# The router folded into the down projection and the residual table, and routing one step sooner

## Chip, cores, metric

One core of a Trainium2 chip. The metric is the device time of one execution in microseconds (us); lower is better. Float32 throughout.

## What is computed

A token tower with one layer, on x of 8 sequences of 2048 token ids (vocabulary 1250, width 128):

```python
h = pe[x]                                    # embedding
h = h + mlstm(layernorm(h))                  # up projection, causal conv of 4 taps, q, k, v, gates,
                                             # 8 heads, chunkwise state, skip, silu gate, down projection
xf = layernorm(h)                            # per token: (h - mean) / sqrt(var + eps)
logits = xf @ Wr.T + br                      # router, 8 experts
top2_prob, top2_idx = top_k(softmax(logits), 2)
e = gelu(xf @ W1[e] + b1[e]) @ W2[e] + b2[e] # the two chosen experts of a token, 128 -> 256 -> 128
h = h + sum over the two of top2_prob * e
```

## The kernel before

**Prologue.** The layer norm of an embedding row depends on the token id alone, so the kernel first makes two tables in HBM over the 1250 ids, in 10 tiles of 125: `table_x` (the first half of the up projection) and `table_po` (the embedding itself, 128 floats, used as the residual, and silu of the second half of the up projection, 256 floats). The table loop is lines 603 and 611 on TensorE (turn a tile, multiply it by `w_up`) and lines 939 and 942 on VectorE (copies out of PSUM). SP (SyncE) issues all weight loads ahead of it and the two table stores behind it (lines 473 and 476). GpSimd then gathers the rows of a step's tokens from the tables (line 1609).

**Mixer.** 32 steps; a step `st` (number `st.n`, 0 to 31) is a chunk of 128 tokens of a group of four sequences, the two groups alternating. Each engine's program is a function `slot(st)`, written out by hand and run for every step; engines meet only at semaphores. `slot(st)` works on several steps at once: it begins step `nx` = n+1 (conv, gates, factors), does the attention of step n, ends step `pv` = n-1 (gated output, down projection, residual), normalises step `pp` = n-2 and routes step `ppp` = n-3. The order on TensorE is: turn_x(nx) L628, wq and wk L644, turn_h and turn_og of pv L651 and L660, turn_k L671, project_vg(nx) L686, half of the scores L711, project_down(pv) L697, rank(ppp) L792, the other half of the scores, turn_gates(nx) L722, attend for sequences 0 to 3 (own L738, inter L752, update L761), with turn_factors L730 after sequence 1 and turn_xn(pp) L776 after sequence 2. route(pp) L784 stands within sequence 3, just ahead of its last `own(1)` (L738). The logits go to a PSUM bank, from which VectorE adds the bias (keep_logits L1103).

On VectorE the order is: conv(nx) L962, gate_output(pv) L969 and L974, weigh_k L988, gates of sequences 0 and 1 L981, find_top(ppp) L1110 to L1116, gates 2 and 3, choose(ppp) L1123 to L1136, ln_bias(pp) L1099, half of the score weights L1018, gate_s, add_residual(pv) L1000, place_rows(ppp) L1151, the other half of L1018, rows of the gates ending in row_stab(nx) L1034, the state's decay L993, and sum_heads for sequences 0 to 3 (inter L1051, osum L1057, state L1066), with place_tokens(ppp) and probabilities(ppp) after sequence 0 and keep_factors and row_moments after sequence 1. Just before osum of sequence 3 stand keep_logits(pp) and, in eight steps (n = 15 to 18, 27 to 30), a part of the expert schedule of a finished batch (L1174 to L1198). Then `normalise`: den L1072 to L1078 and h_tm L1081.

The decay matrix of step n+1 goes another way: SP writes row_stab to HBM (L482) and reads it back spread over the partitions (L485), GpSimd masks it (affine_select L1626, two instructions), and ScalarE takes the exponent (L1481). GpSimd's slot is: ln_rstd(pp) by power L1632, scatter of the normalised rows of step n-4 into the experts' regions (L1638, 8 DMAs), 4 gathers from table_po and 4 from table_x (L1609), then the mask of step n+1. ScalarE also makes xn (scale_xn, from h1 with scale and bias of the layer norm) and copies the turned xn out of PSUM (keep_xn L1502).

**Experts.** The 32 steps form three batches (12, 12 and 8 steps) with 56, 56 and 40 tiles of 256 rows each, one expert per tile; a tile is turned (L857), multiplied by w1 (L866), passed through gelu (L1559), multiplied by w2 (L873), and stored (L1564). The first tiles are interleaved by tile number `i` with what routing is left over from the last three steps, `last3`; from tile 24 (`PEELED`) on `move_slots` follows, and the tiles' expert and row come from the schedule in HBM. SP pads the last batch's regions (L497, 8 DMAs) in between its tile loads (L543). Then GpSimd fetches for each token the rows of its two experts (L1670, 256 DMAs), for a batch as soon as all its tiles are stored, and VectorE adds them to h1, weighted.

## Time and profile before

| | |
|---|---|
| median of 3 runs | 1783.4 us (1782.1 to 1783.61) |
| profiled execution, its own time | 1784.5 us |
| its span | 1782.5 us |
| busy, share of the span | TensorE 81%, VectorE 74%, GpSimd 52%, ScalarE 48% |
| first turn of x (mixer begins) | 53.5 us |
| wq of step 0, of step 31 | 76.3 us, 1274.0 us |
| stores of tile 0, of tile 55 | 1323.0 us, 1451.2 us |
| first and last fetch of expert rows | 1453.7 us, 1774.8 us |

Start times are from the timelines of the profiled execution, counted from the start of its span. A row of a timeline is: start in us, duration in us, engine, line, operation, output<-input with shapes, xcount where consecutive instructions of one kind are one row; in brackets the idle time before it and what ended that. PE is TensorE (its ends are modelled), DVE VectorE, ACT ScalarE, POOL GpSimd, SP SyncE; a q behind the name is a DMA issue. PEclk is the granted TensorE clock, 1.00 being full speed.

### The profile page before, as it was taken

The page shows a single profiled execution, that of the slowest core. Times are in us where ns is not written, and L with a number is a line of the kernel's source. Part 1 is how long each engine was busy: PE and PEld are TensorE (multiplying, and loading weights), DVE is VectorE, ACT ScalarE, POOL GpSimd, SP SyncE. Part 2 cuts the span into 40 slices and gives each one's busy share as a digit, 9 for nine tenths or more (in the row PEclk, how much of TensorE's full clock was granted, in tenths as well). Part 3 has the DMA queues.
Part 4 walks back from the last instruction along what each step waited for, and adds up shares of the span by engine and source line. Part 5 has one row for each costly group of instructions (what it writes and reads, how often), then busy time and mean ns, then how long its engine had stood idle before and what let it go on. Part 6 is the DMA issues. An engine that isn't in the chain of part 4 may idle for free. (4 is left out here: it accounts for less than half of the span.)

```text
span 1782.5 us, 33885 instructions
## 1 busy us (share of the span) xinstructions
PE 1449.3 (81%) x10581; PEld 1208.2 (68%) x10581; DVE 1322.8 (74%) x4284; ACT 849.2 (48%) x2175; POOL 929.7 (52%) x882
## 2 busy tenths in 40 slices
PE   3488989998989988889999999888889999998000
PEld 1277777777777776767777877666778899897000
DVE  5268888888888888888888888888866557776222
ACT  1256556666556665555666556555524344443000
POOL 0242346655456654445665456545533027777776
PEclk8689999999999999999999999999989999999555
DMA  2532242333332333433233332332434458787432
GB/s 81 165 110 91 84 143 97 104 112 118 131 108 100 105 124 102 131 121 106 100 105 122 107 139 96 104 119 99 106 92 132 136 165 238 228 235 209 134 100 81
DMA packets 151293, 221.96 MB, mean 125 GB/s; under 512 B 23847, under 2 KB 128333, under 8 KB 147021
## 3 DMA queue, kind: packets, MB, share of 16 engines
q1 hardware_dynamic: 98317, 123.80, 20.4%
q0 software_dynamic: 30912, 76.07, 14.9%
q10 hardware_dynamic: 21888, 19.93, 3.4%
q8 instruction: 87, 1.43, 0.3%
q14 instruction: 89, 0.73, 0.1%
HBM read 159.24 MB, written 60.48 MB: 123 GB/s over the span
## 5 line engine op out<-in xcount | busy, mean ns | idle before, releaser
L1626 POOL TENSOR_SCALAR_AFFINE_SELECT decay<-decay 128x2048 f32<-128x2048 f32 x64 | 126.9, 2001 | 456.5 <-DMA decay<-stab_dram 456.5
L1638 POOL DMA_INDIRECT slot_in<-xn,slot_i x256 | 271.4, 1060 | 118.9 <-issue 74.0
L1481 ACT ACTIVATE decay<-decay,cols 128x128 f32<-128x128 f32 x1024 | 308.6, 387 | 37.2 <-POOL decay L1626 37.2
L1670 POOL DMA_INDIRECT expert_rows<-slot_out,out_slots x256 | 244.4, 955 | 152.1 <-issue 77.4
L738 PE MATMUL bank<-v,decay 128*128 128x132 f32 x2048 | 287.7, 288 | 15.5 <-DVE decay L1018 15.5
L738 PEld LDWEIGHTS bank<-v,decay 128*128 128x128 f32 x2048 | 260.7, 198 | 21.1 <-DVE decay L1018 18.8
L1559 ACT ACTIVATE hidden<-bank,w_now 128x256 f32<-128x256 f32 x304 | 128.0, 471 | 188.9 <-PE bank L866 141.3
L1018 DVE TENSOR_TENSOR decay<-bank,decay 128x512 f32<-128x512 f32 x256 | 164.9, 685 | 51.5 <-ACT decay L1481 49.8
L866 PE MATMUL bank<-tile_xT,w_now 128*128 128x256 f32 x608 | 159.7, 385 | 7.7 <-DVE tile_xT L1310 7.1
L873 PE MATMUL bank<-w_all,hidden 128*128 x1216 | 162.7, 277 | 2.2 <-ACT hidden L1559 2.2
L1609 POOL DMA_INDIRECT x_rows<-table_x,ids_T x132 | 125.6, 951 | 71.3 <-issue 39.9
L873 PEld LDWEIGHTS bank<-w_all,hidden 128*128 128x128 f32 x1216 | 149.4, 194 | 3.0 <-issue 2.9
L686 PE MATMUL bank<-wvg,xm 128*128 128x272 f32 x512 | 130.6, 409 | 19.3 <-ACT xm L1455 17.5
L1609 POOL DMA_INDIRECT po_rows<-table_po,ids_T x128 | 125.7, 982 | 38.5 <-issue 38.3
L644 PE MATMUL bank<-xm,wq 128*128 128x512 f32 x256 | 127.6, 645 | 17.9 <-DVE osum L1057 17.9
L962 DVE SCALAR_TENSOR_TENSOR conv<-bank,taps,conv 128x512 f32<-128x512 f32 x192 | 129.4, 744 | 1.1
L686 PEld LDWEIGHTS bank<-wvg,xm 128*128 128x128 f32 x512 | 92.4, 193 | 51.6 <-ACT xm L1455 26.8
L711 PE MATMUL bank<-qT,kT 32*128 32x128 f32 x2048 | 115.4, 284 | 2.5 <-DVE decay L1018 1.9
L866 PEld LDWEIGHTS bank<-tile_xT,w_now 128*128 128x128 f32 x608 | 104.4, 192 | 18.6 <-DVE tile_xT L1310 9.5
L1066 DVE TENSOR_TENSOR state<-bank,state_d 32x66 f32<-32x66 f32 x512 | 112.8, 220 | 5.2
L644 PE MATMUL bank<-xm,wk 128*128 128x512 f32 x256 | 115.1, 592 | 0.0
L711 PEld LDWEIGHTS bank<-qT,kT 32*128 32x128 f32 x2048 | 102.7, 187 | 15.9 <-issue 11.9
(178 smaller groups left out, 2616.2 us busy)
## 6 DMA issues: line engine op xcount, KB each, us to landing
decay<-stab_dram SPq DMA_DIRECT2D x32, 2048.0 KB, 7.1
tile_rows<-slot_in SPq DMA_DIRECT2D x152, 128.0 KB
slot_out<-tile_out ACTq DMA_DIRECT2D x152, 128.0 KB
h<-h_sb SPq DMA_DIRECT2D x32, 256.0 KB, 2.5
h_again<-h SPq DMA_DIRECT2D x32, 256.0 KB, 3.7
out<-out_rows SPq DMA_DIRECT2D x32, 256.0 KB
slot_in<-xn,slot_i POOLq DMA_INDIRECT x256, 2.3
expert_rows<-slot_out,out_slots POOLq DMA_INDIRECT x256
```

The source lines that it names most:

```text
L644: last = T.matmul(SC[at + m][:, :], w[:, k, m * P:(m + 1) * P], xm[st.g][:, k, :], start=k == 0, stop=k == KT - 1)
L686: last = T.matmul(OX[b % 2][:, 0:INNER + 2 * NH], xm[st.g][:, k, b * L:(b + 1) * L], wvg[:, k, :], start=k == 0, stop=k == KT - 1)
L711: one = T.matmul(SC[r][:, b * L:(b + 1) * L], kT[rows, k, b * L:(b + 1) * L], qT[rows, k, b * L:(b + 1) * L], start=True, stop=True)
L738: last = T.matmul(o[:, k * HPK * E1:(k + 1) * HPK * E1], decay[st.g][:, b * NH + k * HPK + r, 0:L], v1[st.g][:, b, k, r, :, :].rearrange(" ...
L866: T.matmul(bank[1 + t.g + 2 * k][:, 0:TR], w1_now[t.n % AHEAD][:, k * P:(k + 1) * P], tile_xT[t.g][:, :], start=True, stop=True).then_inc( ...
L873: last = T.matmul(bank[6 + t.g][:, r * P:(r + 1) * P], hidden[t.g][:, k, r * P:(r + 1) * P], w2_all[:, bass.ds(e, 1), k * D:(k + 1) * D].r ...
L962: V.scalar_tensor_tensor(at, PJ[k][:, :].rearrange("p (b t) -> p b t", b=G), taps[:, k, TAPS - 1 - by:TAPS - by], at, ALU.mult, ALU.add).t ...
L1018: V.tensor_tensor(e, SC[r][:, :].rearrange("p (b t) -> p b t", b=G), e, ALU.mult).then_inc(sd_ready, 1)
L1481: last = A.activation(e, e, ACT.Exp, bias=cols[st.g][:, 0, b * NH + h:b * NH + h + 1])
L1609: Q.indirect_dma_start(out=rows[st.g][:, b, :], out_offset=None, in_=table[:, :], in_offset=bass.IndirectOffsetOnAxis(ap=ids_T[:, st.c, at ...
L1638: Q.indirect_dma_start(out=slot_in[:, :], out_offset=bass.IndirectOffsetOnAxis(ap=slot_i[st.g][:, j:j + 1], axis=0), in_=xn[st.g][:, j % G ...
L1670: Q.indirect_dma_start(out=expert_rows[st.n % AHEAD][:, j, :], out_offset=None, in_=slot_out[0:rows, :], in_offset=bass.IndirectOffsetOnAx ...
```

## The change

The router matrix `wr` (128 x 8) is centred on the chip: a matmul with a matrix of ones sums its columns, and VectorE takes a 128th of the sum off each entry (`wr_centred`). A row h times `wr_centred` is then (h - mean) times `wr`, so logits = rstd * (h1 @ wr_centred) + br. Since h1 = residual row + y @ wd, the eight unscaled logits are made where the two parts are made: `table_po` gets eight more columns per id (the embedding row times `wr_centred`; a row is 392 floats in place of 384), and `wd` gets eight more columns (`wd @ wr_centred`). h1 in SBUF is 136 wide. Gone are turn_xn, route, keep_xn and the tile xnT; keep_logits multiplies by ln_rstd and adds the bias, both from SBUF, and stands just ahead of find_top.

project_down writes 136 columns per sequence: three sequences in the bank PJ[0], the fourth in OX[1]; so it also waits for gates and v of the step begun in the same slot, add_residual is two instructions, and attend waits for h1 ahead of its first `inter`. find_top, choose, place, rank and probabilities in slot n are for step n-2 in place of n-3, and GpSimd scatters step n-3 in place of n-4. Schedule parts come at n = 14 to 17 and 26 to 29. Behind the mixer two steps are left to route in place of three, `PEELED` is 16 in place of 24, scale_xn of step 30 comes ahead of the tiles and that of step 31 at tile 6, and ScalarE's two table loads at tile 10 in place of 18. In the prologue SP loads wr and wd as third and fourth; the table loop on TensorE has one more matmul per tile.

```diff
-    PO = D + INNER
+    DE = D + NE
+    PO = DE + INNER
...
+            sp.dma_start(wr[:, :], w_r).then_inc(router_in, 16)
+            sp.dma_start(wd[:, :, 0:D], w_down.rearrange("(k p) n -> p k n", p=P)).then_inc(router_in, 16)
             sp.dma_start(ids_i[:, :], x.rearrange("b (c t) -> (b c) t", t=L)).then_inc(ids_in, 16)
-            for dst, src in ((wq, w_q), (wk, w_k), (wd, w_down)):
+            for dst, src in ((wq, w_q), (wk, w_k)):
...
+            sp.wait_ge(trouter_kept, 1)
...
+                    pe_.wait_ge(router_in, 32)
+                    pe_.wait_ge(ones_ready, 1)
+                    T.matmul(bank[5][:, 0:NE], ones_pp[:, :], wr[:, :], start=True, stop=True).then_inc(router_summed, 1)
                     pe_.wait_ge(wup_in, 16)
+                    pe_.wait_ge(router_centred, 1)
                     continue
                 pe_.wait_ge(emb_T_kept, t)
                 if t >= 3:
                     pe_.wait_ge(tx_kept, t - 2)
                     pe_.wait_ge(tog_kept, t - 2)
+                T.matmul(bank[4][0:VR, (t - 1) * NE:t * NE], emb_nT[:, (t - 1) % 2, :], wr_centred[:, :], start=True, stop=True)
                 T.matmul(bank[2 + (t - 1) % 2][0:VR, :], emb_nT[:, (t - 1) % 2, :], wup[:, :], start=True, stop=True).then_inc(up_done, 1)
 
+            for k in range(KT):
+                last = T.transpose(bank[6][:, k * P:(k + 1) * P], wd[:, k, 0:D], ident[:, :])
+            last.then_inc(down_T, 1)
+            pe_.wait_ge(down_T_kept, 1)
+            for k in range(KT):
+                last = T.matmul(bank[5][:, k * NE:(k + 1) * NE], wd_T[:, k, :], wr_centred[:, :], start=True, stop=True)
+            last.then_inc(down_router, 1)
...
+                    if st.n < NSTEP - 2:
+                        wait(pe_, gates_biased, G, st.next.next, G)
+                        wait(pe_, v_kept, G, st.next.next, G)
                 else:
                     wait(pe_, state_kept, G, st, 3)
                 for b in range(G):
+                    to = PJ[0][:, b * DE:(b + 1) * DE] if b < G - 1 else OX[1][:, 0:DE]
                     for k in range(KT):
-                        last = T.matmul(PJ[0][:, b * D:(b + 1) * D], y[:, k, b * L:(b + 1) * L], wd[:, k, :], start=k == 0, stop=k == KT - 1)
+                        last = T.matmul(to, y[:, k, b * L:(b + 1) * L], wd[:, k, :], start=k == 0, stop=k == KT - 1)
                 last.then_inc(down_proj, 1)
...
+                if b == 0:
+                    wait(pe_, h1_summed, 1, st.prev, 1)
...
-                if between is not None:
-                    between()
                 own(1).then_inc(heads_out, 1)
 
-            def turn_xn(st, factors=None, to=SC[3]):
-
-                wait(pe_, xn_ready, 1, st, 1)
-                if factors is not None:
-                    wait(pe_, cols_kept, 1, factors, 1)
-                for b in range(G):
-                    last = T.transpose(to[:, b * L:(b + 1) * L], xn[st.g][:, b, :], ident[:, :])
-                last.then_inc(xn_T, 1)
-
-            def route(st):
-                wait(pe_, xn_T_kept, 1, st, 1)
-                if not (isinstance(st.c, int) and st.n >= 2 * NC - 3):
-                    wait(pe_, row_steps, 5, st.next.next.next, 1)
-                for b in range(G):
-                    last = T.matmul(PJ[1][:, b * NE:(b + 1) * NE], xnT[:, b * L:(b + 1) * L], wr[:, :], start=True, stop=True)
-                last.then_inc(logits_out, 1)
-
             def rank(st):
 
                 wait(pe_, onehot_ready, 1, st, 1)
-                if not (isinstance(st.c, int) and st.n >= 2 * NC - 3):
-                    wait(pe_, k_tm_kept, 2, st.next.next.next, 2)
+                if st.n < NSTEP - 2:
...
-                if ppp.exists:
-                    rank(ppp)
-                    if ends_batch(ppp):
-                        totals(ppp)
+                if pp.exists:
+                    rank(pp)
+                    if ends_batch(pp):
+                        totals(pp)
                 score(st, 1)
-                if ppp.exists and ends_batch(ppp):
-                    pe_.wait_ge(total_kept, batch_of(ppp) + 1)
+                if pp.exists and ends_batch(pp):
...
-                if pp.exists:
-                    turn_xn(pp, None if is_last(st) else nx)
-                attend(st, 3, lambda: route(pp) if pp.exists else None)
+                attend(st, 3)
...
-                    rank(last3[0])
-                if i == 4:
-                    wait(pe_, place_steps, 4, last3[0], 1)
-                    turn_xn(last3[1], to=PJ[1])
+                    rank(LAST.prev)
                 if i == 6:
-                    route(last3[1])
-                if i == 9:
-                    wait(pe_, top_steps, 4, last3[1], 1)
-                    rank(last3[1])
-                if i == 12:
-                    wait(pe_, place_steps, 4, last3[1], 1)
-                    turn_xn(last3[2], to=PJ[1])
-                if i == 14:
-                    route(last3[2])
-                if i == 17:
-                    wait(pe_, top_steps, 4, last3[2], 1)
-                    rank(last3[2])
-                    totals(last3[2])
+                    wait(pe_, place_steps, 4, LAST.prev, 1)
+                    rank(LAST)
+                    totals(LAST)
...
+            V.memset(ones_pp[:, :], 1.0).then_inc(ones_ready, 1)
...
+            dve.wait_ge(router_summed, 1)
+            V.scalar_tensor_tensor(wr_centred[:, :], bank[5][:, 0:NE], -1.0 / D, wr[:, :], ALU.mult, ALU.add).then_inc(router_centred, 1)
...
+            V.tensor_tensor(tpo_sb[:, :, D:DE], bank[4][0:VR, 0:VT * NE].rearrange("p (t e) -> p t e", e=NE),
+                            spread[:, :].unsqueeze(2).broadcast_to([VR, VT, NE]), ALU.mult).then_inc(trouter_kept, 1)
+            dve.wait_ge(down_T, 1)
+            V.tensor_copy(wd_T[:, :, :], bank[6][:, 0:KT * P].rearrange("p (k n) -> p k n", k=KT)).then_inc(down_T_kept, 1)
+            dve.wait_ge(down_router, 1)
+            V.tensor_copy(wd[:, :, D:DE], bank[5][:, 0:KT * NE].rearrange("p (k e) -> p k e", k=KT)).then_inc(down_router_kept, 1)
...
-                V.tensor_tensor(h1_sb[st.g][:, :, :], PJ[0][:, :].rearrange("p (b d) -> p b d", b=G), po_rows[st.g][:, :, 0:D], ALU.add).then_inc(h1_summed, 1)
...
+                V.tensor_tensor(h1_sb[st.g][:, 0:G - 1, :], PJ[0][:, 0:(G - 1) * DE].rearrange("p (b d) -> p b d", b=G - 1), po_rows[st.g][:, 0:G - 1, 0:DE], ALU.add)
+                V.tensor_tensor(h1_sb[st.g][:, G - 1, :], OX[1][:, 0:DE], po_rows[st.g][:, G - 1, 0:DE], ALU.add).then_inc(h1_summed, 1)
...
-                wait(dve, logits_out, 1, st, 1)
-                V.tensor_tensor(logits[:, :, :], PJ[1][:, 0:G * NE].rearrange("p (b e) -> p b e", b=G), brb[:, :].unsqueeze(1).broadcast_to([P, G, NE]), ALU.add).then_inc(top_steps, 1)
+                wait(dve, ln_scaled, 1, st, 1)
+                V.tensor_tensor(logits[:, :, :], h1_sb[st.g][:, :, D:DE], ln_rstd[:, :].unsqueeze(2).broadcast_to([P, G, NE]), ALU.mult).then_inc(logits_scaled, 1)
+                wait(dve, logits_scaled, 1, st, 1)
+                V.tensor_tensor(logits[:, :, :], logits[:, :, :], brb[:, :].unsqueeze(1).broadcast_to([P, G, NE]), ALU.add).then_inc(top_steps, 1)
...
-                    part = st.n - 2 * CUTS[b + 1] - 3
+                    part = st.n - 2 * CUTS[b + 1] - 2
...
-                    find_top(ppp)
+                if pp.exists:
+                    keep_logits(pp)
+                    find_top(pp)
                 if not is_last(st):
                     bias_gates(nx, (2, 3))
-                if ppp.exists:
-                    choose(ppp)
+                if pp.exists:
+                    choose(pp)
...
-                def between():
-                    if pp.exists:
-                        keep_logits(pp)
-                    parts(st)
-                sum_heads(st, 3, between)
+                sum_heads(st, 3, lambda: parts(st))
...
-            last3 = (LAST.prev.prev, LAST.prev, LAST)
-            find_top(last3[0])
+            keep_logits(LAST.prev)
+            find_top(LAST.prev)
             gate_output(LAST)
-            choose(last3[0])
+            choose(LAST.prev)
+            normalise_rows(LAST.prev)
             add_residual(LAST)
 
             def keep_tile(t):
@@ -1379,38 +1375,27 @@
                 if i:
                     bias_expert(tile(i - 1), e[i - 1])
                 if i == 1:
-                    place_rows(last3[0])
+                    place_rows(LAST.prev)
                 if i == 2:
-                    place_tokens(last3[0])
-                    probabilities(last3[0])
-                    normalise_rows(last3[1])
                     row_moments(LAST)
+                if i == 3:
+                    place_tokens(LAST.prev)
+                if i == 4:
+                    keep_logits(LAST)
+                    find_top(LAST)
+                if i == 5:
+                    choose(LAST)
+                    normalise_rows(LAST)
                 if i == 7:
-                    keep_logits(last3[1])
-                    find_top(last3[1])
+                    place_rows(LAST)
                 if i == 8:
-                    choose(last3[1])
-                if i == 10:
-                    place_rows(last3[1])
-                    normalise_rows(last3[2])
-                if i == 11:
-                    place_tokens(last3[1])
-                if i == 15:
-                    keep_logits(last3[2])
-                    find_top(last3[2])
-                if i == 16:
-                    choose(last3[2])
-                if i == 18:
-                    place_rows(last3[2])
-                if i == 19:
-                    place_tokens(last3[2])
-                    schedule(NB - 1, 0)
-                if i == 20:
-                    probabilities(last3[1])
-                    probabilities(last3[2])
-                    schedule(NB - 1, 1)
-                if i in (21, 22):
-                    schedule(NB - 1, i - 19)
+                    place_tokens(LAST)
+                if 9 <= i < 13:
+                    schedule(NB - 1, i - 9)
+                if i == 13:
+                    probabilities(LAST.prev)
+                if i == 14:
+                    probabilities(LAST)
...
-            def keep_xn(st, out_of=SC[3]):
-                wait(act, xn_T, 1, st, 1)
-                wait(act, logits_out, 1, st.prev, 1)
-                A.activation(xnT[:, :], out_of[:, :], ACT.Copy).then_inc(xn_T_kept, 1)
...
-            exp_top(LAST.prev.prev)
+            scale_xn(LAST.prev)
+            exp_top(LAST.prev)
...
-                if i == 3:
-                    scale_xn(LAST.prev)
-                if i == 11:
+                if i == 6:
                     scale_xn(LAST)
-                if i == 5:
-                    keep_xn(LAST.prev, PJ[1])
-                if i == 13:
-                    keep_xn(LAST, PJ[1])
-                if i == 18:
+                if i == 10:
                     A.preload_act_table_set("natural_log_exp_and_others")
-                    exp_top(LAST.prev)
...
-                if ppp.exists and ppp.prev.exists:
-                    scatter_rows(ppp.prev)
+                if pp.exists and pp.prev.exists:
+                    scatter_rows(pp.prev)
                 gather_po(st)
                 if not is_last(st):
                     gather_x(st.after)
                     mask(st.next)
-                else:
-                    scatter_rows(ppp)
```

## Rows read from the trace of the kernel before

**Rows 1.** Timeline of GpSimd, first and last of 256 fetches.
```profile
1453.71 1.00 POOL L1670 DMA_INDIRECT expert_rows<-slot_out,out_slots  x1 [74.41 <-DMA slot_out<-tile_out]
...
1774.81 0.95 POOL L1670 DMA_INDIRECT expert_rows<-slot_out,out_slots  x1 [0.30 <-issue]
```

**Rows 2.** Timeline of ScalarE's DMA queue: stores of tiles 0, 23, 35 and 55.
```profile
1322.99 0.34 ACTq L1564 DMA_DIRECT2D slot_out<-tile_out  x1
...
1380.89 0.33 ACTq L1564 DMA_DIRECT2D slot_out<-tile_out  x1
...
1411.65 0.33 ACTq L1564 DMA_DIRECT2D slot_out<-tile_out  x1
...
1451.20 0.33 ACTq L1564 DMA_DIRECT2D slot_out<-tile_out  x1
```

**Rows 3.** Waits of VectorE: line, releaser: us in total, times, longest.
```profile
DVE osum L1057 <- PE bank L738: 19.6, 24, 1.0
```

**Rows 4.** Timeline of VectorE in mixer steps 1, 6, 13, 14 and 26.
```profile
156.00 1.90 DVE L1074 TENSOR_TENSOR den<-den,cols 128x32 f32<-128x32 f32 x1
...
345.12 0.22 DVE L1072 SCALAR_TENSOR_TENSOR den<-osum 128x32 f32<-128x32 f32 x1
...
609.60 0.19 DVE L1074 TENSOR_TENSOR den<-den,cols 128x32 f32<-128x32 f32 x1
...
633.94 0.27 DVE L1034 TENSOR_TENSOR row_stab<-row_b,row_m 32x128 f32<-32x128 f32 x1
...
645.10 0.43 DVE L1057 TENSOR_TENSOR osum<-bank,inter 128x264 f32<-128x264 f32 x1 [0.81 <-PE bank L738]
...
646.40 0.53 DVE L1072 SCALAR_TENSOR_TENSOR den<-osum 128x32 f32<-128x32 f32 x1
...
1108.99 1.52 DVE L1072 SCALAR_TENSOR_TENSOR den<-osum 128x32 f32<-128x32 f32 x1
```

**Rows 5.** Timeline of GpSimd: the masks in steps 1 and 14.
```profile
153.90 3.96 POOL L1626 TENSOR_SCALAR_AFFINE_SELECT decay<-decay 128x2048 f32<-128x2048 f32 x2 [21.36 <-DMA decay<-stab_dram]
...
642.90 3.97 POOL L1626 TENSOR_SCALAR_AFFINE_SELECT decay<-decay 128x2048 f32<-128x2048 f32 x2 [11.30 <-DMA decay<-stab_dram]
```

**Rows 6.** Timeline of TensorE in the mixer, the last row among the tiles.
```profile
204.48 4.01 PE L686 MATMUL bank<-wvg,xm 128*128 128x272 f32 x16 [1.47 <-ACT xm L1455]
...
643.04 0.95 PE L784 MATMUL bank<-wr,xnT 128*128 128x8 f32 x8
643.85 1.15 PE L738 MATMUL bank<-v,decay 128*128 128x132 f32 x8
...
661.40 2.05 PE L697 MATMUL bank<-wd,y 128*128 128x128 f32 x16
...
728.16 3.67 PE L644 MATMUL bank<-xm,wq 128*128 128x512 f32 x8 [3.01 <-DVE osum L1057]
...
1192.32 6.56 PE L644 MATMUL bank<-xm,wq 128*128 128x512 f32 x8 [3.27 <-DVE osum L1057]
...
1396.93 0.69 PE L857 MATMUL bank<-ident,tile_rows 128*128 128x128 f32 x2 [3.55 <-DMA tile_rows<-slot_in]
```

**Rows 7.** Timeline of VectorE in step 14's slot after the scores: waits on ScalarE.
```profile
660.28 0.17 DVE L981 TENSOR_TENSOR gates<-bank,gbias 128x16 f32<-128x16 f32 x1 [0.51 <-ACT v L1462]
...
668.42 0.69 DVE L1018 TENSOR_TENSOR decay<-bank,decay 128x512 f32<-128x512 f32 x1 [1.17 <-ACT decay L1481]
```

**Rows 8.** Windows: from:to, length, busy us (instructions) per engine, PEclk, DMA share, GB/s.
```profile
1192.40:1198.60 6.20, 6.20 (x8) 2.60 (x9) 5.90 (x15) 2.49 (x8) 5.08 (x5) 0.54 0.10 32
...
1397.00:1401.00 4.00, 4.00 (x15) 3.53 (x16) 1.22 (x4) 0.47 (x1) 0.00 (x0) 0.50 0.27 80
```

**Rows 9.** Timeline of TensorE in the prologue.
```profile
22.80 1.02 PE L611 MATMUL bank<-wup,emb_nT 128*125 128x512 f32 x2
...
23.87 0.67 PE L611 MATMUL bank<-wup,emb_nT 128*125 128x512 f32 x1
...
53.50 1.94 PE L628 MATMUL bank<-ident,x_rows 128*128 128x128 f32 x8 [23.32 <-DMA x_rows<-table_x,ids_T]
```

More of the change, by code:

```diff
@@ L148, in build @@
         wr = sb("wr", [P, NE])
+        wr_centred = sb("wr_centred", [P, NE])
+        wd_T = sb("wd_T", [P, KT, P])
         brb = sb("brb", [P, NE])
@@ L168, in build @@
         ident = sb("ident", [P, P])
-        h1_sb = [sb(f"h1_sb{g}", [P, G, D]) for g in range(2)]
+        h1_sb = [sb(f"h1_sb{g}", [P, G, DE]) for g in range(2)]
         ln_stats = sb("ln_stats", [P, G, 6])
@@ L293, in build @@
         weights_in = sem("weights_in")
+        router_in = sem("router_in")
+        ones_ready = sem("ones_ready")
+        router_summed = sem("router_summed")
+        router_centred = sem("router_centred")
+        down_T = sem("down_T")
+        down_T_kept = sem("down_T_kept")
+        down_router = sem("down_router")
+        down_router_kept = sem("down_router_kept")
+        trouter_kept = sem("trouter_kept")
         pe_in = sem("pe_in")
@@ L624, in turn_x @@
                         wait(pe_, row_steps, 5, st.prev, 1)
-                        if st.prev.exists and st.prev.prev.exists and st.prev.prev.prev.exists:
-                            wait(pe_, top_steps, 4, st.prev.prev.prev.prev, 1)
                     for b in range(G):
@@ L640, in project_qk @@
                         wait(pe_, cols_kept, 1, st, 1)
-                        if st.prev.exists and st.prev.prev.exists:
-                            wait(pe_, xn_T_kept, 1, st.prev.prev.prev, 1)
                     for k in range(KT):
@@ L717, in turn_gates @@
                 wait(pe_, k_tm_kept, 2, st.prev, 2)
-                ranked = st.prev.prev.prev if st.prev.exists and st.prev.prev.exists else st.prev
-                if ranked.exists:
-                    wait(pe_, place_steps, 4, ranked.prev, 1)
+                if st.prev.exists and st.prev.prev.exists:
+                    wait(pe_, place_steps, 4, st.prev.prev.prev, 1)
                 for j in range(2):
@@ L756, in attend @@
                     wait(pe_, k_tm_kept, 2, st, 2)
-                    wait(pe_, h1_summed, 1, st.prev, 1)
                 if b >= 2:
@@ L848, in _ @@
             project_down(LAST, True)
-            wait(pe_, top_steps, 4, LAST.prev.prev, 1)
             pe_.wait_ge(schedule_in, 16 * (NB - 1))
@@ L1537, in slot @@
                     exp_rows(nx)
-                if pp.exists:
-                    keep_xn(pp)
             first = Step(0, 0)
```

49 lines of the change are left out of this document (21 added, 28 removed).

## The prediction

> **What bounds the kernel now.** I read the profile from its end backwards. The last thing that runs without a gap is GpSimd's fetch of expert rows: 256 gathers, one every 1.25 us, from 1453.7 to 1775.8, and the first of them waited 74.41 us for a store of tile_out [rows 1]. That store is the one of expert tile 55, the last of batch 0, issued at 1451.20 [rows 2]. Nothing after it sets the end: end = store of tile 55 + 331 us. So a gain has to arrive before tile 55 is stored, and three stretches come before that: the prologue, the 32 mixer steps, and 56 tiles.
>
> The tiles: from the store of tile 0 to that of tile 55 are 128.2 us. The last 20 of them take 1.977 each ((1451.20 - 1411.65) / 20), so 55 would take 108.7; the excess is 19.5. Of it 12.4 lie up to tile 23 (57.9 against 45.5) and 7.0 between tiles 23 and 35 [rows 2].
>
> The mixer: in the list of waits VectorE's osum waits 19.6 us, 24 times, for TensorE's line 738 [rows 3]. That is the wait which the change shortens: turn_xn and route stand in front of just that matmul. The question is what VectorE meets once it no longer waits there. The timeline of a step answers it [rows 4]: osum of the fourth sequence has waited 0.81 us when it starts at 645.10; the state follows; den (line 1072) starts at 646.40 and lasts 0.53, though the same instruction lasts 0.22 in another step (345.12) and 1.52 in a third (1108.99). GpSimd's mask runs from 642.90 to 646.87 [rows 5], and den ends at 646.93. I compared den and mask in the 20 steps with no schedule work (n = 3 to 14 and 19 to 26): wherever den lasts over 0.3 us, it ends 0.07 us after the mask. At n=1 den got through between the mask's two instructions, and then its successor at 156.00 lasted 1.90, to 157.90 [rows 4]; that mask ended at 157.86 [rows 5]. So the mixer's beat is a loop without TensorE's last matmul: row_stab ends at 634.21 (633.94 + 0.27) [rows 4], SP writes it out and reads it back, the mask has waited 11.30 us for that DMA and ends at 646.87, 12.66 after row_stab [rows 5]; den's successor starts 0.1 after the mask, and from such a start to the next row_stab's end are 24.6 (609.60 to 634.21) [rows 4]. 12.66 + 0.1 + 24.6 = 37.4, the length of a step.
>
> **A rule beside it.** The Trainium skill, page "SBUF — State Buffer", section "Who interferes with whom", says that a VectorE instruction with two SBUF inputs and a GpSimd instruction that reads SBUF contend for a shared pair of ports, which the earlier one holds for its whole instruction. That speaks against the change's gain in the mixer: by the rule an earlier VectorE only stands longer at the lock and gains near 0, where the list of waits alone would allow 19.6. The rows on den agree with the rule.
>
> **Mixer, regular steps: -2.2.** TensorE loses route (0.81, from 643.04 to the next matmul at 643.85) and turn_xn [rows 6]. VectorE's wait of 0.81 disappears, and its arrival at den moves from 12.2 after row_stab (646.40 - 634.21) to about 11.4. The mask's second half starts 10.7 after row_stab (642.90 + 1.98 - 634.21), so den now starts under that half and still waits to 646.9: no gain in such a step. There is one only where den lasts 0.22 now (n = 6, 8, 21: there a loop through TensorE is as long, I take 0.3 to 0.5 each, 1.3 in all), and where the mask is so late that den slips between its halves and spares its own 0.22 (four steps like 1108.99, 0.9). Bounds 0 and -5.
>
> What is added there: keep_logits is two small VectorE instructions, about 0.42 together (estimated from den's length of 0.22 when it is free), ahead of find_top, while gates of the fourth sequence has waited 0.51 for ScalarE's v [rows 7]: covered, with 0.09 to spare; uncovered it would cost 0.42 x 30 = 13. add_residual in two pieces costs some 0.2 more, ahead of a wait of 1.17 for decay [rows 7]. project_down writes 136 columns for 128, about 0.1 more on TensorE, and now also waits for gates and v of the next step; it started at 661.40 [rows 6] where gates had ended at 660.45 [rows 7]. Behind it in TensorE's queue stand rank and the second half of the scores; I cost that wait at nothing, with 0.9 to spare. Attending the first sequence waits for add_residual earlier in its order, by a few matmuls. ScalarE loses keep_xn, which is late for nothing. Routing one step sooner changes which step's rows GpSimd scatters in a slot, not how many.
>
> **Mixer, the clock: +6.** TensorE idles longer with less work. In the eight steps with schedule parts (n = 15 to 18 and 27 to 30; after the change 14 to 17 and 26 to 29) VectorE's schedule instructions stand under the mask, osum comes late, and wq waits for it: 3.01 us at 728.16, and then wq took 3.67; but 3.27 at 1192.32, and then it took 6.56 [rows 6], at a granted clock of 0.54 [rows 8], almost all at the lower of the two levels. One such drop costs up to 2.9. TensorE will arrive about 1.3 earlier and idle that much longer; one or two more of the eight fall: **+3** (bounds -2, and +8 for three at the full price). The same holds before vg: its waits for xm lie between 0 and 1.47 now and grow by up to 0.98. After 1.47 at 204.48 it took 4.01 [rows 6], its usual length, so up to there the trace shows no drop; some five to eight steps will pass 1.5. vg stands on the loop (xm, vg, v, gates, row_stab); half of a drop like that at wq, 1.5, twice: **+3**, bounds 0 and +10.
>
> **Prologue: +2.6.** The table loop follows TensorE at 1.07 per vocabulary tile (22.80 to 23.87) [rows 9]. A router matmul of eight columns per tile: route's four are 0.81 [rows 6], so 0.20, times 10 = 2.0. The first up projection now also waits for wr_centred, one matmul and one VectorE instruction behind emb_n: 0.6. table_x goes out that much later, and the first turn of x at 53.50 has waited 23.32 for rows gathered from it [rows 9], so all of it shows. Bounds 2.0 and 3.5. Turning wd, its two matmuls and the three VectorE copies come behind the loop, under that wait of 23.32. On SP's queue wr and wd move ahead of ids, wq and wk, whose readers come behind the loop too.
>
> **Last step and start of the tiles: -0.5.** The wait at osum is gone and the last den stands under no mask, about -1.1; keep_logits and the split add, uncovered there, are +0.6. ScalarE's scale_xn moves ahead of the tiles and shares that time with its table load; I take it as hidden.
>
> **Tiles: -6.** Up to tile 23 the routing leftovers of three steps stand among VectorE's tile work, afterwards those of two. One step's share is a third of 12.4, and of the other two turn_xn, route and keep_xn go; the table loads of ScalarE stay. Half of 12.4: -6, bounds -3 and -9. The 7.0 stay: TensorE waits 3.55 for tile_rows [rows 6], whose load stands behind padding DMAs on SP's queue, and then runs at 0.50 of the clock [rows 8]; the pattern only comes eight tiles sooner, still ahead of tile 55.
>
> **Sum.** The profiled execution took 1784.5 (span 1782.5): +2.6 - 2.2 + 6 - 0.5 - 6 = -0.1. The median of the runs, 1783.4, is 1.1 below it, so the forecast is 1784.4 - 1.1 = **1783.3**.
>
> **Rivals.**
> First, the osum wait is the bound after all, and den ends with the mask by chance. For it: 19.6 us in the list of waits [rows 3]. Against it: den's lengths between 0.22 and 1.52 [rows 4]. It gives 1783.4 + 2.6 - 0.5 - 6 - 19.6 = 1760. Chance 0.06.
> Second, slower, by the granted clock: TensorE's longer idles push the steps with parts (+8) and vg (+5) to the lower level: 1783.4 + 2.6 - 2.2 + 13 - 0.5 - 6 = 1790. It ends above 1787 from two or three more drops than I took. For it: 3.27, then 6.56. Against it: 3.01, then 3.67, and 1.47, then 4.01 [rows 6]. Chance 0.25; a keep_logits that is not covered would end there too.
> Third, faster: no stretch falls to the lower level that doesn't now, and the tiles give 9: 1783.4 + 2.6 - 3 - 0.5 - 9 = 1773.5; between that and the forecast I count what ends below 1780. Chance 0.19.
> Last, the forecast: within 0.2% (3.6 us, about what a measurement of this kernel can tell from no change), 0.50.
> The range, 1775 to 1791.5, takes in most of the second and third; the first and the far ends are left out, 0.2 together. Faster 0.06 + 0.19 = 0.25, same 0.50, slower 0.25.
>
> **What would show it.** Right: den lasts 1.0 to 1.5 in regular steps and ends with the mask; a step is 37.3 as before; osum's wait is gone from the list; tile stores 0 and 55 are about 122 apart; the first turn of x comes at about 56. Wrong: steps of 36.5 (the mask does not hold den); vg or wq at 5 us or more in more steps than now; gates waiting behind keep_logits; TensorE's stall for tile_rows grown.

## The result

The changed kernel takes 1767.2 us (median of 5 runs, 1763.9 to 1773.2) against 1782.1 for the kernel before (5 runs, 1777.8 to 1783.6): ratio 0.9921, 95% interval 0.9901 to 0.9942, so about 14 us faster by the ratio. In a later set of runs the same pair gave 0.9926 (0.9901 to 0.9950). The forecast was 1783.3, no change, and the range ended at 1775.0: the time lies below it.

### The profile page after: what moved, and what is told of

Same layout as the page of the kernel before. It is cut to its first block and busy times, and to the rows that moved or that the text cites. A ratio compares the mean times of both kernels' runs of the same rounds, so it can differ in the third digit from the quotient of the medians.

```text
span 1767.2 us, 33092 instructions
## 1 busy us (share of the span) xinstructions
PE 1397.2 (79%) x10225; PEld 1152.4 (65%) x10225; DVE 1344.2 (76%) x4352; ACT 829.1 (47%) x2143; POOL 929.7 (53%) x882
## 5 line engine op out<-in xcount | busy, mean ns | idle before, releaser
L760 PE MATMUL bank<-v,decay 128*128 128x132 f32 x2048 | 270.8, 281 | 27.3 <-DVE decay L1016 27.2
L760 PEld LDWEIGHTS bank<-v,decay 128*128 128x128 f32 x2048 | 247.7, 191 | 35.0 <-DVE decay L1016 33.0
L1424 ACT ACTIVATE conv<-bank,taps 128x512 f32<-128x512 f32 x64 | 40.8, 688 | 298.9 <-PE bank L649 298.8
L1580 POOL DMA_INDIRECT x_rows<-table_x,ids_T x132 | 125.6, 952 | 73.1 <-issue 39.9
L705 PE MATMUL bank<-wvg,xm 128*128 128x272 f32 x512 | 130.3, 408 | 29.9 <-ACT xm L1440 28.9
L663 PE MATMUL bank<-xm,wq 128*128 128x512 f32 x256 | 130.2, 656 | 20.4 <-DVE osum L1055 20.4
```

Of the source, the lines that this page charges most:

```text
L663: last = T.matmul(SC[at + m][:, :], w[:, k, m * P:(m + 1) * P], xm[st.g][:, k, :], start=k == 0, stop=k == KT - 1)
L705: last = T.matmul(OX[b % 2][:, 0:INNER + 2 * NH], xm[st.g][:, k, b * L:(b + 1) * L], wvg[:, k, :], start=k == 0, stop=k == KT - 1)
L760: last = T.matmul(o[:, k * HPK * E1:(k + 1) * HPK * E1], decay[st.g][:, b * NH + k * HPK + r, 0:L], v1[st.g][:, b, k, r, :, :].rearrange(" ...
L1580: Q.indirect_dma_start(out=rows[st.g][:, b, :], out_offset=None, in_=table[:, :], in_offset=bass.IndirectOffsetOnAxis(ap=ids_T[:, st.c, at ...
```

## The profile after

The profiled execution of the changed kernel took 1768.94, its span is 1767.2. GpSimd's fetch of expert rows, first and last:

```profile
1436.18 0.99 POOL L1638 DMA_INDIRECT expert_rows<-slot_out,out_slots  x1 [94.29 <-DMA slot_out<-tile_out]
...
1759.56 0.95 POOL L1638 DMA_INDIRECT expert_rows<-slot_out,out_slots  x1 [0.30 <-issue]
```

ScalarE's DMA queue, stores of tiles 0, 23, 35 and 55, as in [rows 2]:

```profile
1313.65 0.34 ACTq L1542 DMA_DIRECT2D slot_out<-tile_out  x1
...
1370.45 0.33 ACTq L1542 DMA_DIRECT2D slot_out<-tile_out  x1
...
1394.18 0.33 ACTq L1542 DMA_DIRECT2D slot_out<-tile_out  x1
...
1433.73 0.33 ACTq L1542 DMA_DIRECT2D slot_out<-tile_out  x1
```

The end is still the store of tile 55 and a fetch without gaps. From tile 0 to tile 55 are 120.1 us where they were 128.2; tile 55 is stored 17.5 sooner, and the rest takes 333.4 in place of 331.3.

The list of VectorE's waits (line, releaser: us in total, times, longest) has lost the wait of [rows 3] almost wholly:

```profile
DVE osum L1055 <- PE bank L760: 2.5, 3, 1.0
```

VectorE's timeline in steps 4 and 13 of the changed kernel (den is now lines 1070 and 1072, row_stab line 1032):

```profile
267.71 0.22 DVE L1070 SCALAR_TENSOR_TENSOR den<-osum 128x32 f32<-128x32 f32 x1
267.96 1.88 DVE L1072 TENSOR_TENSOR den<-den,cols 128x32 f32<-128x32 f32 x1
...
594.12 0.27 DVE L1032 TENSOR_TENSOR row_stab<-row_b,row_m 32x128 f32<-32x128 f32 x1
...
605.73 1.46 DVE L1070 SCALAR_TENSOR_TENSOR den<-osum 128x32 f32<-128x32 f32 x1
607.22 0.19 DVE L1072 TENSOR_TENSOR den<-den,cols 128x32 f32<-128x32 f32 x1
```

GpSimd's masks in the same two steps:

```profile
265.81 3.99 POOL L1597 TENSOR_SCALAR_AFFINE_SELECT decay<-decay 128x2048 f32<-128x2048 f32 x2 [11.98 <-DMA decay<-stab_dram]
...
603.15 3.96 POOL L1597 TENSOR_SCALAR_AFFINE_SELECT decay<-decay 128x2048 f32<-128x2048 f32 x2 [11.30 <-DMA decay<-stab_dram]
```

In step 13 den arrives 11.34 after the end of row_stab (it was 12.19 in step 14 of [rows 4]), lasts 1.46, and ends 0.08 after the mask (607.19 to 607.11). In step 4 den slips between the mask's halves and its successor lasts 1.88, to 269.84, with the mask ending at 269.80.

TensorE's timeline: table loop, first turn of x, vg after its longest wait from step 2 on, wq of a step with schedule parts, the stall for tile rows:

```profile
22.68 1.10 PE L627 MATMUL bank<-wup,emb_nT 128*125 128x512 f32 x2
...
54.95 1.94 PE L649 MATMUL bank<-ident,x_rows 128*128 128x128 f32 x8 [21.75 <-DMA x_rows<-table_x,ids_T]
...
316.06 4.01 PE L705 MATMUL bank<-wvg,xm 128*128 128x272 f32 x16 [1.47 <-ACT xm L1440]
...
644.96 5.37 PE L663 MATMUL bank<-xm,wq 128*128 128x512 f32 x8 [2.45 <-DVE osum L1055]
...
1364.66 0.44 PE L859 MATMUL bank<-ident,tile_rows 128*128 128x128 f32 x2 [3.60 <-DMA tile_rows<-slot_in]
```

Granted clock (the column before the last two) in two of these places, columns as in [rows 8]; a value between 0.5 and 1 is a stretch with both levels in it:

```profile
644.90:649.90 5.00, 4.94 (x8) 2.19 (x9) 4.68 (x14) 2.27 (x7) 3.88 (x5) 0.66 0.14 43
1364.70:1369.00 4.30, 4.30 (x21) 3.73 (x22) 1.84 (x6) 0.95 (x2) 0.00 (x0) 0.68 0.31 97
```

keep_logits in VectorE's timeline, between the gates, as in [rows 7]:

```profile
618.34 0.17 DVE L978 TENSOR_TENSOR gates<-bank,gbias 128x16 f32<-128x16 f32 x1 [0.70 <-ACT v L1447]
618.43 0.18 DVE L1101 TENSOR_TENSOR logits<-h_sb,ln_rstd 128x32 f32<-128x32 f32 x1
618.65 0.19 DVE L1103 TENSOR_TENSOR logits<-logits,brb 128x32 f32<-128x32 f32 x1
...
620.06 0.37 DVE L978 TENSOR_TENSOR gates<-bank,gbias 128x16 f32<-128x16 f32 x2
```

Its two instructions take the place of the wait of 0.51: gates 2 and 3 now run back to back, without a wait.

Where the time went, stage by stage. Two traces of each kernel are at hand (the second of each comes from the runs below), since single steps differ from one execution to the next; the numbers are means of the two, from the ends of row_stab and the tile stores. "row_stab n" is the row_stab that VectorE makes in slot n:

| stretch | before | changed | difference | forecast |
|---|---|---|---|---|
| start to row_stab of step 1 | 145.9 | 146.5 | +0.6 | +2.6 |
| row_stab 1 to 14, and 19 to 26 (20 regular steps) | 753.5 | 752.1 | -1.4 | -2.2, and +3 for vg |
| row_stab 14 to 19, and 26 to 30 (steps with schedule parts) | 362.1 | 357.5 | -4.6 | +3 |
| row_stab 30 to store of tile 0 | 60.7 | 61.1 | +0.4 | -0.5 |
| stores of tiles 0 to 55 | 128.2 | 120.0 | -8.2 | -6 |
| store of tile 55 to the end | 331.6 | 333.2 | +1.6 | 0 |
| sum | 1782.0 | 1770.4 | -11.6 | -0.1 |

The sum is 2 to 3 us short of the 14 of the runs: both traced executions of the changed kernel took about 2 us more than the median of their set (1768.9 to 1767.2, and 1775.4 to 1773.3).

## The experiments

Two theories. **M**: a regular step is the loop row_stab, SP's write and read, mask, den, and TensorE's time is not in it. **P**: TensorE's freed time made the mixer faster.

**TensorE's work put back.**

```diff
+                filled = pp.exists and not is_last(st)
+                if filled:
+                    fill_turn(nx)      # 4 transposes of ident into SC[3]
-                attend(st, 3)
+                attend(st, 3, (lambda: fill_route(nx)) if filled else None)   # 4 matmuls of 8 columns
```

> The changed kernel with TensorE's removed work put back as work on constants: four transposes ahead of the attention of the fourth sequence and four matmuls of eight columns ahead of its last matmul, in the 29 steps that have a successor and two predecessors; results of these go unused. Theory M (a regular step is the loop row_stab, SP's write and read, mask, den, and TensorE's time is not in it): regular steps stay within 0.3 us of the changed kernel's 37.4, den gets shorter by about 0.8 in most steps and osum waits about 0.8 again; total 0 to 4 us above the changed kernel, 1767 to 1771. Rival P (the mixer's 10 us came from TensorE's freed time): total 10 to 13 above it, 1777 to 1780.

1774.7 us with the kernel before at 1787.0 in the same set: ratio 0.9938 (0.9918 to 0.9958), some 2 to 3 us above the changed kernel's 0.9921 and 0.9926. P, with its 10 to 13, falls for the mixer as a whole; what TensorE's work does in the steps with schedule parts comes further down. VectorE's timeline and, below it, GpSimd's mask in step 12 of this kernel:

```profile
611.03 0.43 DVE L1070 TENSOR_TENSOR osum<-bank,inter 128x264 f32<-128x264 f32 x1 [0.84 <-PE bank L770]
...
612.34 0.66 DVE L1085 SCALAR_TENSOR_TENSOR den<-osum 128x32 f32<-128x32 f32 x1
```

```profile
608.97 3.96 POOL L1612 TENSOR_SCALAR_AFFINE_SELECT decay<-decay 128x2048 f32<-128x2048 f32 x2 [11.29 <-DMA decay<-stab_dram]
```

osum waits again, 21.6 us in its list of waits, and den still ends with the mask. In the 20 regular steps the new waits are 15.0 us and den with its successor is 7.4 shorter; the masks, which end 0.37 later on average, make up the rest. In the 17 plainest steps (n = 3 to 13 without 8, and 19 to 25) a step is 37.89 on average, 0.40 longer than the changed kernel's 37.49 and more than the 0.3 expected (37.79 in the second trace of the changed kernel), but the masks also end later: 13.22 after row_stab in place of 12.85. A step less that span is 24.67 and 24.64 (24.74 and 24.71 in the two traces of the kernel before): the mask's lateness carries the difference, not TensorE.

**The fold alone**, with routing as late as before:

```diff
+                if ppp.exists:
+                    find_top(ppp)
+                if not is_last(st):
+                    bias_gates(nx, (2, 3))
+                if ppp.exists:
+                    choose(ppp)
                 if pp.exists:
                     keep_logits(pp)
-                    find_top(pp)
-                if not is_last(st):
-                    bias_gates(nx, (2, 3))
-                if pp.exists:
-                    choose(pp)
-                if pp.exists:
                     normalise_rows(pp)
...
-        PEELED = 16
+        PEELED = 24
```

> The fold alone: logits from the wider tables, but routing as late as before (step n-3 in slot n, three steps left over beside the tiles, schedule parts at n = 15 to 18 and 27 to 30, 24 tiles before the slots are moved). Theory M with tiles counted apart: the mixer is within 3 us of the changed kernel's, the stores of tiles 0 and 55 lie 126 to 128 us apart as before where the changed kernel has 120; total 1773 to 1777. Rival S (routing sooner also made the eight steps with schedule parts shorter): the mixer is 7 longer as well, total 1780 to 1783. Rival P predicts no more than 1777 either, since TensorE's work is gone here too.

1782.4 with before at 1787.0: 0.9971 (0.9957 to 0.9985). So the fold gives about 5 us and routing sooner about 9 (0.9971 to 0.9921). The total is the one of rival S; theory M with the tiles alone, 1773 to 1777, missed. Tiles 0 to 55 took 125.7, 5.6 more than the changed kernel's, and the mixer, from row_stab of step 1 to that of step 30, 1114.5 against 1107.5 and 1111.7 in two traces of the changed kernel: 3 to 7 longer, as S has it. In the profiled execution the last slot is 6 longer too, where TensorE ran almost all of wq at its lower level (granted clock 0.54 from 1272.8 to 1279.5):

```profile
1272.80 6.71 PE L663 MATMUL bank<-xm,wq 128*128 128x512 f32 x8 [3.30 <-DVE osum L1061]
```

**A shorter mask.** If M holds, bringing the mask's end forward must shorten steps, in the kernel before only down to TensorE's loop.

```diff
-                sp.dma_start(decay[...], stab_dram[st.g].partition_broadcast(P)).then_inc(decay_in[st.g], 16)
+                for j, half_in in ((0, decay_in), (1, decay_in2)):
+                    rows = slice(j * GH // 2, (j + 1) * GH // 2)
+                    sp.dma_start(decay[st.g][:, rows, :]..., stab_dram[st.g, ...].partition_broadcast(P)).then_inc(half_in[st.g], 16)
...
                 for j in range(2):
+                    if j:
+                        wait_dma(pool, decay_in2, st)
```

> The changed kernel with the load of the decay matrix split into two DMAs of 16 rows each, each with its own semaphore, so that GpSimd masks the first half while the second is under way. Theory M: the mask ends 1.5 to 2 us sooner after row_stab, and steps fall until another loop holds them (TensorE to y, or the sum of VectorE's work), I estimate 36.4 from the rows of TensorE's loop: about 1 us in each of some 28 steps, total 1735 to 1748. Rival P (TensorE's or VectorE's own work holds the steps): less than 4 us, 1763 to 1771.

> The same split in the kernel before. Theory M: the loop through TensorE's last matmul of the step (with turn_xn and route in it) is 37.3, nearly as long as the mask's loop of 37.5, so little can be gained: 3 to 8 us, total 1774 to 1780, and so the change is worth 30 or more under the split where it is 15 without it. Rival P (the mask never held the steps): 0 to 2 gained, and the change is worth the same 15 under the split.

The changed kernel: 1746.7 (0.9774, 0.9750 to 0.9799). The kernel before: 1757.9 (0.9843, 0.9821 to 0.9865), far below the 1774 to 1780 that M had been read to allow, and the change is worth 12 us under the split, not 30. Its regular steps stopped where M says: 37.31 to 37.33 in 13 of the 17 plainest. (The changed kernel's with two parts are 36.96 in the middle, but 37.36 on average, since three of them take 38.3 to 39.9.) What had been left out is the steps with schedule parts: that stretch fell to 344.7 from 365.3 and 358.9 in the two traces of the kernel before, and with it 14 to 20 of some 29 us. VectorE's schedule instructions stand under the mask too, so an earlier mask frees them, and no wq in that stretch took longer than 4.5 us any more. With four parts:

> The changed kernel with the load of the decay matrix and the mask in four parts of 8 rows, each masked as it lands. By theory M the mask ends up to 1 us sooner than with two parts (10.6 us after row_stab there), and steps fall from 36.9 towards TensorE's loop of some 36.4: total 5 to 12 below the two halves' 1746.7, 1735 to 1742. If issuing four DMAs costs SP and the queue as much as the mask saves: 1744 to 1752.

> The kernel before with the load of the decay matrix and the mask in four parts. Theory M: with two parts its regular steps already stand at TensorE's loop, 37.32, so four parts give at most 2 us more in the steps with schedule parts: 1752 to 1758 where two parts gave 1757.9; against the changed kernel's 1733.3 with four parts the change is then worth 19 to 25 us, more than the 14 it is worth under the long mask. Rival P (TensorE's removed work is not on any loop): four parts gain as much here as in the changed kernel, about 13, to 1743 to 1748, and the change is worth 10 to 14.

The changed kernel took 1733.3 (0.9692, 0.9665 to 0.9719), the kernel before 1750.6 (0.9799, 0.9786 to 0.9813). VectorE in step 13 of the kernel before with four parts, row_stab, the fourth osum with its wait for TensorE, den and the next row_stab:

```profile
588.30 0.27 DVE L1039 TENSOR_TENSOR row_stab<-row_b,row_m 32x128 f32<-32x128 f32 x1
...
599.46 0.43 DVE L1062 TENSOR_TENSOR osum<-bank,inter 128x264 f32<-128x264 f32 x1 [0.65 <-PE bank L743]
...
600.76 0.21 DVE L1077 SCALAR_TENSOR_TENSOR den<-osum 128x32 f32<-128x32 f32 x1
...
625.62 0.27 DVE L1039 TENSOR_TENSOR row_stab<-row_b,row_m 32x128 f32<-32x128 f32 x1
```

The last part of its mask, which ends 1.7 before den starts:

```profile
598.00 1.09 POOL L1633 TENSOR_SCALAR_AFFINE_SELECT decay<-decay 128x1024 f32<-128x1024 f32 x1 [0.15 <-DMA decay<-stab_dram]
```

And row_stab, den and the next row_stab of the changed kernel with four parts:

```profile
583.80 0.27 DVE L1037 TENSOR_TENSOR row_stab<-row_b,row_m 32x128 f32<-32x128 f32 x1
...
595.91 0.22 DVE L1075 SCALAR_TENSOR_TENSOR den<-osum 128x32 f32<-128x32 f32 x1
...
620.79 0.27 DVE L1037 TENSOR_TENSOR row_stab<-row_b,row_m 32x128 f32<-32x128 f32 x1
```

The first step is 37.32, now the loop through TensorE, as 16 of the 17 plainest are (37.31 to 37.33), and the second 36.99 (36.79 on average). So the removed work of TensorE does count once the mask is out of the way: the 20 regular steps take 745.5 and 735.6, 10 us apart where the two traces of each kernel with the whole mask are 1.4 apart. By the ratios the change is worth 0.9799 - 0.9692 = 0.0107, 19 us, with four parts, 12 with two, 14 with one; the intervals of these three overlap, so it is the steps that show it and not the totals. The changed kernel with four parts is the fastest of all, 3% below the kernel before.

**The steps with schedule parts.** SP issues eight padding DMAs in slots 16 and 28, right behind the load of the decay matrix. Before, the mask after them meets part 1 of the schedule; now, with the parts a step sooner, part 2. Theory **D**: that place decides. Rival **C**: executions differ by chance. Edits of one line each (late_pads_late has the first two):

```diff
-                    part = st.n - 2 * CUTS[b + 1] - 2
+                    part = st.n - 2 * CUTS[b + 1] - 3          # parts_late, late_pads_late
...
-                    if st.n == 2 * CUTS[b + 1] + 4:            # padding DMAs
+                    if st.n == 2 * CUTS[b + 1] + 5:            # late_pads_late, before_pads_late
+                    if st.n == 2 * CUTS[b + 1] + 3:            # pads_early
```

> The changed kernel once more, to stand beside the three others of this call on the same chip. The stretch looked at is the sum of two: from row_stab of step 14 to that of step 19, and of step 26 to that of step 30, which hold the schedule parts; it was 365.3 us in the kernel before, 358.2 in the changed one, 364.5 in the fold alone. Theory D (the place of the parts against SP's padding DMAs of slots 16 and 28 decides): 356 to 360 again. Rival C (landing times of the decay load and the clock's level differ from one execution to the next by as much): anywhere from 354 to 366.

> The changed kernel with the schedule parts a step later, at n = 15 to 18 and 27 to 30 as before, and nothing else; then the padding DMAs of slots 16 and 28 fall on part 1 again. Theory D: the stretch is 363 to 366, total 4 to 8 us above the changed kernel. Rival C: no order, total within 3 of the changed kernel.

> As parts_late, with the padding DMAs issued a slot later too (17 and 29), so that they fall on part 2 as in the changed kernel. Theory D: the stretch is back at 357 to 360, total within 2 of the changed kernel. Rival C: no difference from parts_late beyond 3 us either way.

> The changed kernel with the padding DMAs a slot earlier (15 and 27), so that they fall on part 1 as in the kernel before, with the parts left at 14 to 17 and 26 to 29. Theory D: the stretch is 361 to 366, total 3 to 7 above the changed kernel. Rival C: total within 3 of it.

> The kernel before once more, for a second trace of it. The stretch (row_stab of step 14 to 19 plus 26 to 30) was 365.3 us. Theory D (padding DMAs on part 1): 362 to 367 again. Rival C (chance between executions): anywhere from 354 to 366.

> The kernel before with SP's padding DMAs a slot later (17 and 29 in place of 16 and 28), so that they fall on part 2 of the schedule in place of part 1, and nothing else. Theory D: the stretch falls from 365 to 356 to 360 and the total by 4 to 8 us, so that the place of the parts alone is about half of the change's gain. Rival C: total within 3 of the kernel before.

| kernel | padding falls on | ratio to before | stretch | of it wq's time over 3.66 | rest |
|---|---|---|---|---|---|
| before (two traces) | part 1 | 1, 0.9993 | 365.3, 358.9 | 9.7, 3.3 | 355.6, 355.6 |
| before_pads_late | part 2 | 0.9980 (0.9963 to 0.9997) | 357.8 | 4.8 | 353.0 |
| pe_refilled | part 2 | 0.9938 | 355.1 | 3.0 | 352.1 |
| fold_only | part 1 | 0.9971 | 364.5 | 13.4 | 351.1 |
| parts_late | part 1 | 0.9951 (0.9934 to 0.9968) | 362.0 | 11.4 | 350.6 |
| pads_early | part 1 | 0.9957 (0.9938 to 0.9976) | 363.0 | 10.9 | 352.1 |
| changed (two traces) | part 2 | 0.9921, 0.9926 | 358.2, 356.8 | 10.3, 8.1 | 347.9, 348.7 |
| late_pads_late | part 2 | 0.9948 (0.9931 to 0.9966) | 357.3 | 9.2 | 348.1 |

("wq's time" sums, over the calls above 4.5 us in the stretch, what they take over 3.66. Where the parts come late, part 3 of the second batch lies behind the stretch; that part lengthens a step little, slot 17 of the changed kernel takes 37.15.) Neither theory holds alone. The stretch as a whole doesn't follow D: before_again has 358.9 with the padding on part 1, against 362 to 367 expected, and the totals don't separate either: moving the padding in the kernel before gave 2 to 4 us (medians 1787.4 and 1785.2, ratio 0.9980) where 4 to 8 were expected, and late_pads_late, which D puts level with the changed kernel, stands 0.0022 above it, with intervals that overlap. But with wq's drops to the lower level taken out, the stretches of the ten traces fit a sum of three effects: the padding on part 2 is worth 3 us (355.6 to 352.6, and 351.3 to 348.2), TensorE's removed work 4.4 (355.6 to 351.3, and 352.6 to 348.2), and the drops cost 5.3 more without that work (10.5 on average against 5.2). This sum was found after the runs, from one or two traces of each kernel; no total confirms it. Why the padding matters is in the rows of late_pads_late, step 17, mask and VectorE:

```profile
764.12 3.97 POOL L1597 TENSOR_SCALAR_AFFINE_SELECT decay<-decay 128x2048 f32<-128x2048 f32 x2 [16.93 <-DMA decay<-stab_dram]
```

```profile
764.27 1.88 DVE L1196 TENSOR_TENSOR shift_by<-shift 128x7 f32<-128x7 f32 x1
766.07 0.15 DVE L1198 TENSOR_REDUCE tile_shift<-past_by 128x1 f32<-128x8 f32 x1
766.14 0.41 DVE L1055 TENSOR_TENSOR osum<-bank,inter 128x264 f32<-128x264 f32 x1
```

The decay load behind which the padding stands lands about 1 us later than those of the steps beside it. Under part 2 the mask then comes so late that VectorE is held by its first half only and osum starts at 766.14, 1.95 before the mask ends (768.09); in parts_late, with part 1 there, osum starts with the mask's end, 13.93 after row_stab. Where the 4.4 comes from can be followed one step further. In the nine steps of this stretch the mask ends 13.6 after row_stab in the kernel before and 12.9 in the changed one, while in regular steps the two are alike (12.9). Nearly all of that lies between the issue of the decay load and its landing: 7.6 to 8.0 us on average over the nine steps in each of the four traces with TensorE's work, 7.2 to 7.4 in each of the six without it; the 0.46 between the two groups makes 4.1 in nine steps. Why the load lands sooner is not shown; no run took that apart.

## Why the prediction was wrong

**What bounds: right.** The fetch and tile 55, and the mask's loop in regular steps. These fell by 1.4 where 2.2 was forecast, and the bounds 0 and -5 hold it. Between the two profiled executions 14.6 us of osum's waits went there, and den with its successor grew from 12.8 us over their free lengths to 25.7. A step less the mask's span after row_stab is 24.6 to 24.8 in all ten traces without a split mask. I had taken n = 6, 8 and 21 for the steps where a loop through TensorE is as long; in the profiled execution it is seven of the 20, at 37.32 to 37.33 (n = 5, 6, 12, 13, 21, 23 and 25), and n = 8, at 37.90, is not one. The first rival (osum's wait, 1760) falls with pe_refilled. The third rival's 1773.5 came nearest to the result, but by luck: its condition, that no stretch falls to the lower level that didn't before, was not met. The rule of the Trainium skill, page "SBUF — State Buffer", section "Who interferes with whom", holds in the rows: den and its successor, with two SBUF inputs, end 0.04 to 0.08 after the mask in steps 4 and 13. The same section counts tensor_scalar among those that can enter a two-port mode and so contend; the trace agrees. In step 15 of the changed kernel, with the mask running from 681.02 to 684.98, VectorE's timeline has a TENSOR_SCALAR of 8 columns that lasts 2.05, where the same instruction for the last batch, among the tiles and under no mask, takes 0.22:

```profile
682.96 2.05 DVE L1185 TENSOR_SCALAR past<-tiles_end,tile_f 128x8 f32<-128x8 f32 x1
...
1334.68 0.22 DVE L1185 TENSOR_SCALAR past<-tiles_end,tile_f 128x8 f32<-128x8 f32 x1
```

**The step that failed: "Mixer, the clock", in the steps with schedule parts.** I put +3 there and measured -4.6, a miss of 7.6. The clock's cost came about as forecast: wq took longer than 4.5 us, partly or wholly at the lower level, in 5 to 7 of 31 steps in each of the six traces without TensorE's work, and in 1 to 5 of the four traces with it. That is +5.3 on average over the ten, and +2.7 (9.2 against 6.5) in the two traces of each kernel that the -4.6 comes from; between single traces it swings by 6. Its reason was not the forecast one, a wait longer by 1.3 each time: wq's waits for osum are 20.4 us in 10 in the changed kernel and 17.9 in 8 before, the longest 3.5 and 3.3, and wq fell after 1.91 at one place and not after 3.01 at another. What I had not put into the sum at all were two gains, 4.4 and 3.0: I took the time from row_stab to osum in those steps as fixed by a mask that the change leaves alone, and didn't follow the moved parts past the padding DMAs on SP's queue. With them, 2.7 - 4.4 - 3.0 = -4.7. The size of each gain rests on the sum above, and the cause of the 4.4 stays open.

**vg: +3, one drop in two executions.** Its waits for xm grew, from 17.5 us in all to 28.9 in the two profiled executions, but from step 2 on none passed 1.47, where I had some reach 2.4. In the profiled execution of the changed kernel it took 4.01 in each of those steps. In the second trace one fell, after a wait of only 1.15, at a granted clock of 0.57:

```profile
1079.31 6.86 PE L705 MATMUL bank<-wvg,xm 128*128 128x272 f32 x16 [1.15 <-ACT xm L1440]
```

That is 2.85 over 4.01, 1.4 in the mean of the two, and it lies in the regular steps of the table, whose -1.4 holds it. The same happened in late_pads_late (5.59) and, with TensorE's work still there, in before_pads_late (5.62 after 1.36), so the change's part in it is not shown.

**Tiles: -6, measured -8.2**, within the bounds -3 and -9. The leftovers shrank from 12.4 to 5.6 (56.8 from tile 0 to 23, less 45.5 and the stall's 5.7, which now lies there), and the stall from 7.0 to 5.7.

**Prologue: +2.6.** The table loop takes 1.19 per tile where it took 1.07, so a router matmul costs 0.12 there and not route's 0.20. The first turn of x comes 1.5 and 2.0 later in the two pairs of traces; 0.6 is left by row_stab of step 1.

**Fetch: 0, measured +1.6.** 256 gathers took 323 us in place of 321, with no gap; it wasn't studied.

**The range** ended at 1775.0, and even all lower bounds together (+2.0, -5, -2, 0, -0.5, -9) give only 1783.4 - 14.5 = 1768.9, since that of the parts was -2 where -4.6 was measured. It also took a single trace of before as the kernel: the five runs of the changed kernel alone lie between 1763.9 and 1773.2, and in a later set between 1764.0 and 1778.4.

## What to carry to other kernels

A wait that ends last in the list of waits is worth only what the next wait leaves of it: here most of osum's waits in the regular steps turned into a longer den, and a shorter mask was worth 26 to 41 us by itself. Move a step in a hand-written order only after laying it beside every queue whose DMAs stay where they are; and cost the steps of a loop that differ from the rest from their own rows, both ways. Where single steps swing with a DMA's landing, take two traces of the kernel before as the base.

## What was unexpected in the hardware

Less work on TensorE went with slower work elsewhere: with four transposes and four small matmuls a step put back, one wq of 31 took longer than 4.5 us, against 7 and 5 without; in the kernel before it was 5 and 2. The load of 2 MB for the decay matrix lands with a spread: the mask's end after row_stab lay between 12.2 and 15.4 in regular steps of different traces, and the step with it. Splitting that load and the mask into four brought the kernel before 36 us and the changed one some 41, although the bytes are the same.
